# A deformable-convolution and attention kernel: another layout of the gather table, the first image held in the ring, and the constants spread over three queues

**Profiler page.** One profiled execution on the slowest core, in us unless ns is written; L12 is line 12 of the kernel. 1 busy time (PEld: TensorE's weight loads), 2 busy tenths in 40 slices (PEclk: granted clock), 3 DMA queues, 4 the chain that ended last, 5 costly groups with the idle time before them and its releaser, 6 DMA issues.

```text
span 9387.2 us, 80500 instructions
## 1 busy us (share of the span) xinstructions
PE 4701.1 (50%) x20608; PEld 3011.6 (32%) x20608; DVE 5842.8 (62%) x10633; ACT 2460.3 (26%) x6169; POOL 6705.1 (71%) x7062
## 2 busy tenths in 40 slices
PE   2224455545574446535555445654557454553357
PEld 1112233323342224322333233432334232432234
DVE  1346567666666666756676657665667666655564
ACT  0001223322242223312333222322223122321234
POOL 0677777777777777777777777777777777777760
PEclk8656777767786668766777677776778666776678
DMA  4432223222323222323232223222232222222210
GB/s 67 122 73 70 70 67 79 71 69 70 77 65 75 70 70 70 76 69 77 59 81 69 71 70 77 69 71 68 71 76 71 69 73 66 57 62 62 63 48 7
DMA packets 923281, 648.75 MB, mean 69 GB/s; under 512 B 598742, under 2 KB 803006, under 8 KB 922880
## 3 DMA queue, kind: packets, MB, share of 16 engines
q0 software_dynamic: 225824, 462.94, 18.4%
q1 hardware_dynamic: 697056, 181.06, 9.3%
HBM read 573.13 MB, written 121.75 MB: 74 GB/s over the span
## 4 chain that ended last, share of the span: by engine, by line
POOL 63%; issue 24%; DVE 4%; SPq 3%; PE 3%; DMA 2%; ACT 0%; POOLq 0%; DVEq 0%; another core or an unknown queue 0%; ACTq 0%
POOL ring L601 63%; SPq L499 1%; DVE y L875 1%; PE bank L1285 1%; SPq L386 1%; PE bank L1255 1%; DMA ring<-corner_table,idx_r 1%; SPq L460 1%; DMA corner_table<-v 0%; PE bank L1263 0%; DMA corner_table<-projected 0%; DMA wts_r<-corner_weight 0%; DVE o L1140 0%; DMA corner_weight<-wts_s 0%; DVE cmax L961 0%
## 5 line engine op out<-in xcount | busy, mean ns | idle before, releaser
L601 POOL DMA_INDIRECT ring<-corner_table,idx_r x7056 | 6703.7, 950 | 2411.6 <-issue 2137.0
L865 DVE TENSOR_TENSOR ring<-ring,bank 128x4608 f32<-128x4608 f32 (+1 forms) x196 | 970.6, 4952 | 1684.9 <-POOLq L612 1683.7
L875 DVE TENSOR_REDUCE y<-ring 128x128 f32<-128x4608 f32 (+1 forms) x196 | 1574.3, 8032 | 17.8 <-remote 15.0
L1285 PE MATMUL bank<-v,pT 112*112 112x128 f32 x7168 | 1071.2, 304 | 774.0 <-DVE pT L981 767.6
L1285 PEld LDWEIGHTS bank<-v,pT 112*112 112x112 f32 x7168 | 1012.9, 203 | 1081.0 <-DVE pT L981 826.6
L1255 PE MATMUL bank<-kT,qT 128*112 128x448 f32 x1792 | 946.7, 626 | 5.5 <-ACT v L680 5.5
L1263 PE MATMUL bank<-ident,arena 112*112 112x112 f32 x3584 | 589.7, 296 | 711.8 <-ACT arena L704 709.1
L1377 PE MATMUL bank<-w_ex,xnT 128*112 128x512 f32 x896 | 682.2, 903 | 351.3 <-ACT arena L773 351.3
L961 DVE TENSOR_REDUCE cmax<-arena 112x1 f32<-112x448 f32 x896 | 538.0, 616 | 510.9 <-ACT arena L689 497.1
L704 ACT ACTIVATE arena<-arena,nmax 112x448 f32<-112x448 f32 x896 | 591.0, 660 | 702.1 <-DVE nmax L967 699.8
L1263 PEld LDWEIGHTS bank<-ident,arena 112*112 112x112 f32 x3584 | 449.7, 153 | 861.0 <-ACT arena L704 746.6
(11 more groups left out here) (129 smaller groups left out, 5579.4 us busy)
## 6 DMA issues: line engine op xcount, KB each, us to landing
ring<-corner_table,idx_r POOLq DMA_INDIRECT x7056
corner_table<-projected SPq DMA_DIRECT2D x224, 224.0 KB
corner_weight<-wts_s SPq DMA_DIRECT2D x56, 252.0 KB, 3.4
wts_r<-corner_weight SPq DMA_DIRECT2D x196, 72.0 KB
corner_table<-v SPq DMA_DIRECT2D x6, 2166.0 KB
xin<-in_x SPq DMA_DIRECT2D x56, 224.0 KB, 3.0
projected<-proj SPq DMA_DIRECT2D x56, 224.0 KB
x<-in_x SPq DMA_DIRECT2D x28, 448.0 KB, 4.9
```

The lines of the kernel that those rows point to most:

```text
L601: pool.indirect_dma_start(ring[:, r, e * CORNERS:(e + 1) * CORNERS, :].rearrange("p s c -> p (s c)"), None, source, bass.IndirectOffsetOnA ...
L865: dve.tensor_tensor(corners, corners, wts_p.unsqueeze(2).broadcast_to([128, GP * CORNERS, CG]), ALU.mult)\
L875: dve.tensor_reduce(y[:, k % BLK % 2].rearrange("p (g c) -> p g c", g=G), ring[:, bass.ds(t % RING, 1)].rearrange("p o (g e) c -> p (o g) ...
L1285: ins = pe.matmul(bank[1][0:TT, 0:C], pT[:, c % 2, t], v[:, NT * c + t], start=(c == 0 and t == 0), stop=(c == j and t == NT - 1))
```

**Old kernel.**

| | us |
|---|---|
| time, median of 3 runs | 9392.51 (9391.21 to 9393.09) |
| the profiled execution's own time, and its span | 9389.01, 9387.2 |
| GpSimd busy (71%) | 6705.1 |
| VectorE busy (62%) | 5842.8 |
| TensorE busy (50%) | 4701.1 |
| ScalarE busy (26%) | 2460.3 |
| first gather and last gather start | 232.1, 9116.4 |

**Reference program.**

```python
# x: (8, 56, 56, 128) float32
xp = x @ w_in + b_in                                  # projection, later sampled
h = depthwise_conv3x3(x, dw_w) + dw_b
h = gelu((h - bn_m) * (bn_g / sqrt(bn_v + 1e-5)) + bn_b)
offset = (h @ w_off + b_off).reshape(8, 56, 56, 4, 9, 2)   # 4 groups x 9 points
mask = softmax((h @ w_msk + b_msk).reshape(8, 56, 56, 4, 9))
# each point reads 4 corners (y0/y1, x0/x1) of the zero-padded xp, 32 channels a group,
# at its own offset position, and weights them bilinearly and by mask
y = bilinear_sample_and_sum(pad(xp), offset, mask) @ w_out + b_out
x = x + gamma1 * layer_norm(y, ln1_g, ln1_b)
m = gelu(x @ w_fc1 + b_fc1) @ w_fc2 + b_fc2
x = x + gamma2 * layer_norm(m, ln2_g, ln2_b)
t = x.reshape(8, 3136, 128)
t = t + causal_attention(ln(t), Wq, Wk, Wv)
t = t + top2_of_8_experts(ln(t), router_w, router_b, expert_w, expert_b)
```

**Patch.** The table's row becomes one column of one position: 256 bytes with the two rows y and y+1 of one x and group, laid out with x innermost. A gather still moves 512 bytes an index, which are now two neighbouring rows of the table (x and x+1). The projection is stored straight from SBUF, in four transfers a chunk of 896 pieces of 128 bytes, where four transfers of 1792 such pieces and a bounce through HBM stood; a chunk's projection has its tokens in another order so that each partition holds one column. Only the border places of the table are zeroed, by four small transfers for each of the three places, where the other two places were zeroed whole. All seven chunks of image 0's x and of its projection lie in the ring buffers, still empty at that time. The constants are loaded by SyncE, ScalarE and GpSimd, some of them packed into one array outside the kernel, and each is waited for where it is used. The front of chunk 0 is made inside the first image's projection loop. The gather loop is three loops with the tables they may read. The diff, cut to its core (the weights of the corners are stored in the order x, y instead of y, x, and the index offsets of groups and images follow the new layout):

```diff
 
-    proj_d = nc.dram_tensor("projected", (2, CH, C), F32).ap()
-    table = nc.dram_tensor("corner_table", (TABLES * POS * POS * G, CORNERS * CG), F32).ap()
+    table = nc.dram_tensor("column_table", (TABLES * POS * G * PAD, 2 * CG), F32).ap()
     idx_d = nc.dram_tensor("corner_index", (NTOK, GP), U32).ap()
     wts_d = nc.dram_tensor("corner_weight", (NTOK, GP * CORNERS), F32).ap()
...
 
         ring = sb("ring", [128, RING, GP * CORNERS, CG])
+        x0 = ring[0:TT].rearrange("p r e c -> p (r e c)")[:, 0:NJ * NT * C]\
+            .rearrange("p (j t c) -> p j t c", j=NJ, c=C)
+        proj0 = ring[0:TT].rearrange("p r e c -> p (r e c)")[:, NJ * NT * C:2 * NJ * NT * C]\
+            .rearrange("p (j t c) -> p j t c", j=NJ, c=C)
         idx_r = sb("idx_r", [128, RING, GP], U32)
...
-        table_v = table.rearrange("(n y x g) d -> n y x g d", n=TABLES, y=POS, x=POS, g=G)
+        BV, BG, BB, BM, DB, DW = range(6)
+
+        table_v = table.rearrange("(n y g x) (b d) -> n y g x b d", n=TABLES, y=POS, g=G, x=PAD, b=2)
         x_ch = x.rearrange("n (j t r) w c -> n j (r w) t c", j=NJ, t=NT, r=2)
...
-
         NCONST = [0]
-        other_places = table.rearrange("(n y x g) d -> n y x g d", n=TABLES, y=POS, x=POS, g=G)[1:]            .rearrange("n y x g d -> (n y) x (g d)")
-        ZERO_STORES = NJ - 1
+        BORDERS = 4
+
+        def zero_borders(eng, n, count):
+
+            for y0, below in ((0, 0), (POS - 1, 1)):
+                eng.dma_start(table_v[n, y0, :, 1:1 + IMG, below].rearrange("g x d -> x g d"),
+                              zeros[0:IMG, 0:G * CG].rearrange("p (g d) -> p g d", g=G)).then_inc(count, 16)
+            for x_ in (0, PAD - 1):
+                eng.dma_start(table_v[n, :, :, x_].rearrange("y g b d -> y g (b d)"),
+                              zeros[0:POS, :].rearrange("p (g d) -> p g d", g=G)).then_inc(count, 16)
+
         STORES = 16 * CORNERS
 
         def primed(eng, sems):
...
             first_image()
-            for f in range(LEAD):
+            for f in range(1, LEAD):
                 experts_front(None, (0, f), None, 0, 0)
             tile(0, 0, 0)
...
+            sp.dma_start(x0[:, 0], x_ch[0, 0]).then_inc(x0_in[0], 16)
+            sp.dma_start(ident[:, :], consts["ident"]).then_inc(ident_in, 16)
+            sp.dma_start(w_in[:, :], w["w_in"]).then_inc(w_in_in, 16)
+            sp.dma_start(x0[:, 1], x_ch[0, 1]).then_inc(x0_in[1], 16)
+            sp.dma_start(b_in[:, :], w["b_in"].partition_broadcast(TT)).then_inc(b_in_in, 16)
+            for c in range(2, NJ):
+                sp.dma_start(x0[:, c], x_ch[0, c]).then_inc(x0_in[c], 16)
+
+            sp.dma_start(b_out[:, :], w["b_out"].partition_broadcast(128)).then_inc(tok_out, 16)
+            sp.dma_start(b_fc2[:, :], w["b_fc2"].partition_broadcast(128)).then_inc(o_out, 16)
 
             sp.wait_ge(zeroed, 1)
-            for y0 in (0, POS - 1):
-                sp.dma_start(table_v[0, y0].rearrange("x g d -> x (g d)"), zeros).then_inc(border_out, 16)
-            for x0 in (0, POS - 1):
-                sp.dma_start(table_v[0, 1:POS - 1, x0].rearrange("y g d -> y (g d)"), zeros[0:POS - 2, :])\
-                    .then_inc(border_out, 16)
-            sp.wait_ge(border_out, 16 * 4)
-
+            zero_borders(sp, 0, border_out)
 
             def load_x(i, c):
 
@@ -445,72 +417,52 @@
                 sp.sem_inc(passed, 1)
...
-            def store_projected(i, c):
+            def fill_table(i, c):
+
+                source = proj0[:, c] if isinstance(i, int) and i == 0 else proj[:, c % 2]
                 sp.wait_ge(f_proj_kept, FIRST + i * NJ + c + 1)
                 sp.sem_inc(passed, 1)
-                sp.dma_start(proj_d[c % 2].rearrange("(t p) c -> p t c", p=TT), proj[:, c % 2])\
-                    .then_inc(proj_out[c % 2], 16)
-
-            def fill_table(i, c):
-
-                sp.wait_ge(proj_out[c % 2], (i * per_parity(c) + c // 2) * 16 + 16)
-                sp.sem_inc(passed, 1)
-                for slot in range(CORNERS):
-                    y0, x0 = ROWS * c + 1 - slot // 2, 1 - slot % 2
-                    sp.dma_start(table_v[i % TABLES, y0:y0 + ROWS, x0:x0 + IMG, :, slot * CG:(slot + 1) * CG]
-                                 .rearrange("y x g d -> y (x g) d"),
-                                 proj_d[c % 2].rearrange("(y x) (g d) -> y (x g) d", y=ROWS, g=G))\
-                        .then_inc(table_out[c % 2], 16)
-
...
-            def front(p, f):
-                i, j = 2 * p + f // NJ, f % NJ
-
-                i1, fresh = {0: (i, (2, 3)), 1: (i, (4,)), 2: (i, (5,)), 3: (i, (6,)), 5: (i + 1, (0, 1))}\
-                    .get(j, (i, ()))
-                if not (isinstance(i1, int) and (i1 == 0 or i1 >= N)):
-                    for c in fresh:
-                        load_x(i1, c)
-                if isinstance(i, int) and i == 1 and j == 0:
-                    sp.wait_ge(table_zeroed, 16 * ZERO_STORES)
-
-                for c in turned_in(i, j):
-                    store_projected(i, c)
-                for c in turned_in(i, j):
-                    fill_table(i, c)
-                if isinstance(i, int) and i == 0 and j < NJ - 1:
-
-                    y0 = j * (TABLES - 1) * POS // (NJ - 1)
-                    y1 = (j + 1) * (TABLES - 1) * POS // (NJ - 1)
-                    sp.dma_start(other_places[y0:y1].rearrange("y x d -> x y d"),
-                                 zeros.unsqueeze(1).broadcast_to([POS, y1 - y0, G * CORNERS * CG]))\
-                        .then_inc(table_zeroed, 16)
+                for below in range(2):
+                    for half in range(2):
+                        y0 = ROWS * c + 1 - below + half * NT
+                        sp.dma_start(table_v[i % TABLES, y0:y0 + NT, :, 1:1 + IMG, below]
+                                     .rearrange("t g x d -> x (t g) d"),
...
+                            .then_inc(table_out[c % 2], 16)
+
+            def store_corners(i, j):
                 sp.wait_ge(f_iw_made, FIRST + i * NJ + j + 1)
                 sp.sem_inc(passed, 1)
                 sp.dma_start(idx_ch[i, j], idx_s[:, j % 2].rearrange("p (t e) -> p t e", t=NT))\
                     .then_inc(iw_out[j % 2], 16)
                 sp.dma_start(wts_ch[i, j], wts_s[:, j % 2].rearrange("p (t e) -> p t e", t=NT))\
                     .then_inc(iw_out[j % 2], 16)
-                if isinstance(i, int) and i == 0 and j < 2:
-
-                    if j == 0:
-                        for par in range(2):
-                            sp.wait_ge(table_out[par], STORES * per_parity(par))
-                    sp.wait_ge(iw_out[j], PRIMED + 32)
-                    for r in ((0, 1, 2), (3,))[j]:
-                        assert (r + 1) * 128 <= (j + 1) * CH
-                        ring_load(0, r)
-                    if j == 0:
-                        sp.dma_start(x1[:, :, :], x_slot[0]).then_inc(xb_in, 16)
+
+            def first_image():
+                for c in range(NJ):
+                    if c == NJ - 2:
+                        store_corners(0, 0)
+                    fill_table(0, c)
+                sp.wait_ge(iw_out[0], PRIMED + 32)
+                for r in range(3):
+                    ring_load(0, r)
+                sp.dma_start(x1[:, :, :], x_slot[0]).then_inc(xb_in, 16)
+
+            def front(p, f):
+                i, j = 2 * p + f // NJ, f % NJ
+
+                i1, fresh = {0: (i, (2, 3)), 1: (i, (4,)), 2: (i, (5,)), 3: (i, (6,)), 5: (i + 1, (0, 1))}\
+                    .get(j, (i, ()))
+                if not (isinstance(i1, int) and (i1 == 0 or i1 >= N)):
+                    for c in fresh:
+                        load_x(i1, c)
+                for c in turned_in(i, j):
+                    fill_table(i, c)
+                store_corners(i, j)
+                if isinstance(i, int) and i == 0 and j == 1:
+
+                    sp.wait_ge(iw_out[1], PRIMED + 32)
+                    ring_load(0, 3)
...
@@ -588,9 +540,36 @@
 
         @block.gpsimd
         def _(pool):
+            def const(dst, src):
+                pool.dma_start(dst, src).then_inc(cst_in, 16)
+                NCONST[0] += 1
+
             pool.memset(zeros, 0.0).then_inc(zeroed, 1)
-
             pool.dma_start(gidx[:, :], consts["gidx"]).then_inc(gathered[RING - 1], 16)
+            with nc.allow_non_contiguous_dma("constants"):
+                const(w_out[:, :], w["w_out"])
+                const(w_fc1[:, :], w["w_fc1"])
+                const(w_fc2[:, :, :], w["w_fc2"].rearrange("(m p) c -> p m c", p=C))
+                const(b_fc1[:, :], w["b_fc1"].rearrange("(m p) -> p m", p=C))
+                for k, (g_, a_, c_) in enumerate((("gamma1", "ln1_g", "ln1_b"), ("gamma2", "ln2_g", "ln2_b"))):
+                    const(gamma[:, k, :], w[g_].partition_broadcast(128))
+                    const(ln_a[:, k, :], w[a_].partition_broadcast(128))
+                    const(ln_c[:, k, :], w[c_].partition_broadcast(128))
```

(185 more changed lines are left out.)

66 lines of the change are left out of this document (26 added, 40 removed).

**Forecast.** The prediction took GpSimd to bound the kernel, with time to gain only in the head and one stall: 9392.5 - 140 (head) - 34 (stall) = 9218.5 us, predicted as 9218 us, range 9190 to 9262 us.

**After the run.** Change in run time: -2.2%.

| | before | after |
|---|---|---|
| time, median of 4 runs each, us | 9391.86 (9391.02 to 9393.09) | 9185.65 (9180.54 to 9186.57) |
| profiled execution, its span, us | 9389.01, 9387.2 | 9186.57, 9184.7 |
| first and last gather start, us | 232.1, 9116.4 | 53.6, 8911.8 |

The kernel is faster: the ratio of the times is 0.9779, with a 95% interval of 0.9762 to 0.9796. The two spans differ by 202.5 us, and they part into three pieces: the head until the first gather is 178.5 us shorter (232.1 to 53.6), the stretch from the first gather to the last is 26.1 us shorter (8884.3 to 8858.2), and the tail behind the last gather's start is 2.1 us longer (270.8 to 272.9).

The account below looks back on a forecast made before the run.

Parts of the forecast that it names:

- What bounds the kernel: GpSimd, from first gather to last: only 266.1 us of its waits are for data, 2137.0 us are pauses between gathers.
- The size of the head: Time before the first gather, 232.1 us; first gather forecast at 92 us, 140 us of the first wait of 230.0 gone.
- the 28 table transfers of image 0: In the head: half the pieces, 1.3 to 2.6 us each, 36 to 73 us from about 20 us on.
- index stores and ring loads: End of the head, after the table transfers; with them the first gather starts at an estimated 92 us.
- The stall: GpSimd's second stall, behind the fourth tile, about 36 us, ending behind border stores; 34 us expected to go.
- The fronts: Beside four tiles of gathers (180 us): seven at an estimated 25 us, 175 us; may still stall the fifth tile.
- The gathers and the tail: 7056 gathers keep number, bytes and 944 ns each; the tail, about 271 us behind the last gather's start, keeps its work.
- The fear that a gather over two rows of the table costs a second descriptor's time: In the gathers: even 10% more on 944 ns adds 666 us, for 9885 us; slower by over 0.2% had chance 0.05.

**Why the prediction was right in its direction and its mechanism, and low in the gain.**

The main cause, outright: SyncE's queue, which moves the constants, x, the table and the indices, was held by transfers of very many small pieces and by the zeroing of two whole table places, and GpSimd, whose gathers set the time of the rest, could not start. The change lets the first gather start at 53.6 us where it started at 232.1. These 178.5 us and 31.8 us of a stall of GpSimd behind the fourth tile that is gone, less 7.8 us of small losses, make the 202.5 us by which the profiled spans differ.

- **What bounds the kernel: right.** It was said that GpSimd is never long without work after the first gather, so that only the head (the time until that gather) and one stall can give time. With single parts of the change put into the old kernel, the time moved with these two: with the weights and biases of offsets and mask packed, the first gather came 72.5 us earlier and the kernel took 73.3 us less; with only the borders zeroed, 27 us of head and 33 us of waits behind it went and the kernel took 56.5 us less; with the column table stored straight from SBUF on top of both, 55.1 us earlier gave 55.4 us less.
- **The size of the head: wrong, and the step that put the time below the range.** The first gather was forecast at 92 us, for 140 us less; it came at 53.6 us, for 178.5 us less. The term that was mis-sized is the 28 table transfers of image 0, forecast at 1.3 to 2.6 us each, 36 to 73 us in all. They held SyncE's queue for 22.6 us, 0.8 us each, and all had been issued 24 us after the first. The forecast's lower bound is half of the old duration, because a transfer has half the pieces. But the time of one piece fell too: eight old transfers back to back took 19.12 us, 2.39 us each or 1.3 ns a piece, and the new ones 0.9 ns a piece, so that a transfer came down to about a third and not to a half. The old ones read their pieces from HBM and wrote them to HBM, the new ones read SBUF; whether the source or the order of the pieces makes the difference was not tried. Against the middle of that term, 54.5 us, the 24 us are 31 us less. The path behind the stores was mis-sized as well: from the last table store to the first gather 4 us passed, 13 us less than the middle of the sum leaves for index stores and ring loads. The other way, the first table store came at 25.6 us where 20 was forecast. Together these are the 38 us by which the first gather came early.
- **Where the head's time came from: told as one sum, and three measured causes.** Packing the weights and biases of offsets and mask, and nothing else, took 73.3 us off the old kernel: four loads of 4-byte pieces and the plain load behind them had held the queue for 60 us, and the constants after them ran in their backlog. Zeroing only the borders took 56.5 us alone. Storing the column table straight from SBUF took 55.4 us more on top of both. Together that is 187 us of 206, and 23.3 us of head were then left to the rest of the change. Taken out of the new kernel, image 0's seven places in the ring were worth some 14 us of head, since with two buffers in their place the first gather started at 67.9 us, TensorE having waited 22.6 us for x; chunk 0's front inside the first loop was worth 1.8 us. In the whole times both differences lie within the intervals. Some 7 us are put down to no part; the constants on three queues were not tried alone.
- **The stall: right.** 34 us were to go of the 36 us that GpSimd waited for indices and weights behind its first wait, and 31.8 went. With the borders alone changed the waits went down as well, to 3.1 us, and with only the constants packed a wait of 32.1 us stayed. It was said that the stall ends behind border stores; these stores, 2166 KB each, were in fact the zeroing of the two whole places. The fronts (the work on one chunk that ends in its indices and weights) were forecast at 25 us each; their index stores come 10 to 12 us apart in the kernel after, so the stall had more room than was thought.
- **The gathers and the tail: right, with a small loss.** A gather's median stayed at 944 ns, GpSimd's busy time rose by 5.7 us and the tail behind the last gather's start by 2.1 us. What made these few microseconds was not tried. The fear that a gather over two rows of the table costs a second descriptor's time, 10% or more, did not come true.

Of the 4-byte loads the Trainium skill, in "DMA: Bandwidth & Descriptors", section "Rules for kernel authors", says that a non-contiguous last dimension becomes one descriptor per element and that it should be made contiguous. This case's trace agrees: between 20 and 60 us of the kernel before, the DMA engines moved 9129 packets with 0.04 MB in all, about 4 bytes each. The queue stood 20.04 and 16.07 us at two of the four strided loads and 19.98 us at the plain load behind them, and 0.43 us at each of the two packed ones.

The same page of the Trainium skill, section "Issuing engines are not separate DMA queues", says that starting transfers from several engines saves only the starting engine's time. No run here has the spread over three queues alone. With the 4-byte loads packed and all constants on SyncE's queue, most constants took 0.43 us each and the last was issued at 18 us; with the column table added to that, the first table store came at 27.33 us. In the kernel after, with the constants on three queues, it came at 25.60 us, and the DMA engines were 0.99 busy from 14 to 25 us. As far as they go, these traces agree.

**What to carry to other kernels.**

When the engine that bounds a kernel starts late, list what the issuing queue was held by until then, transfer by transfer: a transfer that "takes" 20 us on a queue can be waiting for the pieces in front of it, as the plain load of w_msk (19.98 us) and the small store of the indices (20.62 us) were here, so look at what stands ahead of it; and everything behind it is delayed too. Look for 4-byte pieces in loads of constants first, since packing an array outside the kernel needs no change to the program's order. Zero what is read and not written otherwise, and no more.

**What the runs showed of the hardware that was not expected.**

Between 20 and 60 us of the kernel before nothing but the loads of 4-byte pieces was under way, and the DMA engines had little to do (columns: window, its length, busy time and number for PE, PEld, DVE, ACT and POOL, then granted clock, DMA share, GB/s):

```profile
20.00:60.00 40.00, 0.00 (x0) 0.00 (x0) 0.00 (x0) 0.00 (x0) 0.00 (x0) 1.00 0.12 1
```

The mean share of the 16 engines is 0.12, at 1 GB/s, while the queue stood; a burst of some 3 us in this stretch reaches 0.9, and outside it the share stays near 0.1 or below. So the hold is not a full load of the DMA engines. Which part of the path sets it was not tried.

While the kernel after stores image 0's table, the DMA engines are nearly full (same columns):

```profile
25.00:50.00 25.00, 16.17 (x72) 11.56 (x71) 13.00 (x37) 3.74 (x6) 0.00 (x0) 0.73 0.93 143
```

There a store of 896 pieces of 128 bytes from SBUF to HBM took 0.82 us of the queue, 0.9 ns a piece; for the later images the median is 0.46 us. A transfer of 1792 such pieces from HBM to HBM took 2.67 us, 1.5 ns a piece, at a DMA share of 0.72 in its stretch (175.46 to 194.60 us). By these shares, what is left of the head in the kernel after is in the main the work of the DMA engines themselves: with chunk 0's front moved behind the loop, the last projection was finished at 27.2 us and the stores still ran until 48 us.

The gathers are slowed only a little beside image 0's fronts. In the kernel after, one started every 1.29 us in the 50 us from 53 us on, with single ones busy for 1.14 us, and every 1.25 us in a quiet stretch of the kernel before (495 to 545 us).
